# Experts' second product with W2 held and slots streamed, its rows turned back in the next expert

**Trace summary.** The page is one execution under the profiler, slowest core; times in us unless marked ns, Lnnn a source line. Parts: engine busy times, 40 slices in busy tenths (PEclk is TensorE's granted clock), DMA queues, the critical chain, the costliest instruction groups (busy, mean ns, idle before and its releaser), DMA issues.

```text
span 466.9 us, 8927 instructions
## 1 busy us (share of the span) xinstructions
PE 416.1 (89%) x2681; PEld 349.7 (75%) x2681; DVE 352.3 (75%) x1171; ACT 276.0 (59%) x682; POOL 183.9 (39%) x195
## 2 busy tenths in 40 slices
PE   1867999999989899999999999858888879989994
PEld 0634777777755699999999999457766778879773
DVE  5728989999774385586577577168998889989985
ACT  1748988888534365457447444216666378688670
POOL 5303244777787000000000000388885376566620
PEclk9987999999998599999999999959999999999999
DMA  9997000111000424734644520122100000000014
GB/s 260 243 366 253 1 1 2 51 54 48 31 20 27 149 90 148 236 99 153 225 131 165 176 93 29 59 81 61 36 19 2 1 0 3 1 0 0 1 41 141
DMA packets 34431, 40.79 MB, mean 87 GB/s; under 512 B 7630, under 2 KB 30182, under 8 KB 34264
## 3 DMA queue, kind: packets, MB, share of 16 engines
q1 hardware_dynamic: 29064, 32.41, 21.7%
q0 software_dynamic: 3728, 7.86, 5.1%
q10 hardware_dynamic: 1600, 0.05, 0.2%
HBM read 31.93 MB, written 11.53 MB: 93 GB/s over the span
## 4 chain that ended last, share of the span: by engine, by line
PE 57%; DVE 12%; issue 12%; POOL 10%; ACT 5%; DMA 3%; DVEq 1%; SPq 0%; POOLq 0%; ACTq 0%
PE bank L1608 6%; PE bank L1522 6%; POOL gath L499 6%; PE bank L1623 5%; PE bank L1788 5%; PE bank L1789 5%; PE bank L1790 5%; PE bank L1771 4%; PE bank L1772 4%; PE bank L1773 4%; PE bank L1596 3%; DVE yb L1406 2%; DVE xnT L1442 2%; POOL rstd L516 2%; PE bank L1593 2%
## 5 line engine op out<-in xcount | busy, mean ns | idle before, releaser
L499 POOL DMA_INDIRECT gath<-experts_dram,dest x32 | 34.2, 1067 | 155.2 <-DMA experts_dram<-y_sb 147.2
L1788 PE MATMUL bank<-w_hi,h_hi 128*128 128x256 f32 (+1 forms) x192 | 54.9, 286 | 0.0
L1789 PE MATMUL bank<-w_lo,h_hi 128*128 128x256 f32 (+1 forms) x192 | 53.8, 280 | 0.0
L1790 PE MATMUL bank<-w_hi,h_lo 128*128 128x256 f32 (+1 forms) x192 | 53.8, 280 | 0.0
L1623 PEld LDWEIGHTS bank<-v_aug,scratch 128*128 128x128 f32 x256 | 33.4, 191 | 14.4 <-issue 10.8
L741 ACT CAST w_hi<-w_raw 128x1024 fp32r<-128x1024 f32 x16 | 16.7, 1044 | 42.8 <-PE bank L1790 42.8
L1771 PE MATMUL bank<-xT_hi,w_hi 128*128 128x320 f32 x128 | 40.8, 319 | 1.1 <-issue 1.1
L749 ACT ACTIVATE h_ring<-bank,b_cur 128x320 f32<-128x320 f32 x64 | 33.0, 527 | 13.1 <-PE bank L1773 13.0
L1772 PE MATMUL bank<-xT_lo,w_hi 128*128 128x320 f32 x128 | 40.6, 317 | 0.0
L1773 PE MATMUL bank<-xT_hi,w_lo 128*128 128x320 f32 x128 | 40.5, 317 | 0.0
L510 POOL TENSOR_TENSOR hg_lo<-xnT,hg_hi 128x512 fp32r<-128x512 f32 x24 | 31.0, 1295 | 23.5 <-ACT hg_hi L780 23.5
(11 more groups left out here) (221 smaller groups left out, 1292.2 us busy)
## 6 DMA issues: line engine op xcount, KB each, us to landing
w_raw<-in_L_ffn_w SPq DMA_DIRECT2D x16, 1024.0 KB, 5.5
slots_dram<-zero_row POOLq DMA_DIRECT2D x1, 2560.0 KB, 14.9
xres<-in_x SPq DMA_DIRECT2D x4, 512.0 KB, 7.6
ctx_tok<-in_ctx SPq DMA_DIRECT2D x4, 512.0 KB, 8.4
xin<-slots_dram SPq DMA_DIRECT2D x8, 256.0 KB, 4.9
experts_dram<-y_sb SPq DMA_DIRECT2D x8, 256.0 KB, 2.6
wraw<-in_L_ffn_qweights SPq DMA_DIRECT2D x6, 256.0 KB, 10.7
out_x<-o_sb SPq DMA_DIRECT2D x3, 512.0 KB, 2.9
```

What stands on the lines that cost most here:

```text
L499: pool.indirect_dma_start(out=gath[:, b % 4, k, :], out_offset=None, in_=experts_dram[:, :], in_offset=bass.IndirectOffsetOnAxis(ap=dest[: ...
L1788: mm(dst, h_hi[:, f, ms], w2_hi[:, f, :], start=(f == 0), stop=False)
L1789: mm(dst, h_hi[:, f, ms], w2_lo[:, f, :], start=False, stop=False)
L1790: ins = mm(dst, h_lo[:, f, ms], w2_hi[:, f, :], start=False, stop=(f == FC - 1))
```

**Starting point.**

| what | value |
|---|---|
| median of 3 runs | 468.85 us (468.8 to 469.95) |
| profiled execution: time, span | 468.67 us, 466.9 us |
| TensorE / VectorE / ScalarE / GpSimd busy, share of the span | 89% / 75% / 59% / 39% |
| mean granted TensorE clock | 0.958 |
| chain that ended last: TensorE, VectorE, issue, GpSimd | 57%, 12%, 12%, 10% |
| L1277, the addition of b2, VectorE, 24 times | 422 ns each |
| L1771, idle TensorE ahead of it, put down to issue | 1.1 us in all |
| L499, gather on GpSimd, idle ahead of it, put down to the store of expert rows | 147.2 us |

**Task.**

```python
logits = xf @ gate_w + gate_b                       # 2048 tokens, 8 experts, top 2
C = int(1.25 * S / E)                               # the first 320 tokens of each expert
...
xin = x_pad[idx]                                    # 8 x 320 x 256
h = relu(einsum('ecd,edh->ech', xin, w1) + b1[:, None, :])   # hidden size 1024
out = einsum('ech,ehd->ecd', h, w2) + b2[:, None, :]
...                                                 # weighted, added back to the tokens
```

**Change tried.** The second product holds W2 and streams the 320 slots, with all 128-wide pieces of the hidden layer in the outer loop, so its result has features on partitions. VectorE adds b2 there, as a column. TensorE turns the result back into rows after the fourth piece of the next expert's first product, and ScalarE copies the rows out during that product's last three pieces. The next expert's slots are turned after the fourth piece of the second product. The loops over experts are unrolled, the rows of expert e-1 are stored in expert e, and b2 is loaded as 16 rows with other small vectors in place of a copy for each partition.

```diff
-            sp.dma_start(b2_row[:, :, :], b2.partition_broadcast(P)).then_inc(b2_in, 16)
...
+                    if f >= FC - MT and e >= 1:
+                        rows_out(e - 1, f - (FC - MT))
+            def rows_out(e, m):
+                if m == 0:
+                    act.wait_ge(y_turned, e + 1)
...
+                nc.scalar.copy(y_sb[0:n, e % 2, m, :], bank[4 + m // 2][0:n, at:at + D]).then_inc(row_ready, 1)
...
             def expert(e, j, follows=True):
                 hidden(e)
                 if follows:
                     slots_lo(e + 1, 1 - j)
                     w1_second(e + 1, 0)
-                if not first:
-                    dve.wait_ge(y_out[j], 16 * e - 16 * j)
-                result(e, j, 0)
-                if follows:
                     w1_second(e + 1, 1)
-                result(e, j, 1)
-                result(e, j, 2)
+                for c in range(DC):
+                    result(e, c)
...
+                vec.tensor_scalar(yT_sb[:, c, :], bank[6 + c][:, 0:CAP], cols[:, at:at + 1], None,
+                                  ALU.add).then_inc(yT_ready, 1)
...
+                    if f == 3 and e >= 1:
+                        turn_rows(e - 1)
+            def results(e):
...
+                for f in range(FC):
+                    pe.wait_ge(h_lo_ready, FC * e + (f + 1))
+                    pe.wait_ge(w2_lo_ready, 2 * e + (f // H2 + 1))
+                    for c in range(DC):
+                        dst, cs = bank[6 + c][:, 0:CAP], slice(c * P, (c + 1) * P)
+                        mm(dst, w2_hi[:, f, cs], h_hi[:, f, :], start=(f == 0), stop=False)
+                        mm(dst, w2_lo[:, f, cs], h_hi[:, f, :], start=False, stop=False)
+                        ins = mm(dst, w2_hi[:, f, cs], h_lo[:, f, :], start=False, stop=(f == FC - 1))
+                        if f == FC - 1:
+                            ins.then_inc(y_done, 1)
+                    if f == 3 and e + 1 < E:
+                        turn_slots(e + 1, (e + 1) % 2)
+            def turn_rows(e):
...
                 for m in range(MT):
                     n = P if m < MT - 1 else MTAIL
...
+                    for c in range(DC):
+                        at = m % 2 * D + c * P
+                        ins = turn(bank[4 + m // 2][0:n, at:at + P], yT_sb[:, c, m * P:m * P + n])
+                ins.then_inc(y_turned, 1)
...
+            for e in range(E):
+                hidden(e, e % 2, e == 0)
+                results(e)
+            turn_rows(E - 1)
```

More of the change, by code:

```diff
@@ L94, in mega_kernel @@
         wT_lo = sb("wT_lo", [P, NL, DC, D], F32R)
-        b2_row = sb("b2_row", [P, E, D])
         STRIP = P // (2 * DC)
@@ L113, in mega_kernel @@
             E * FC + (2 * NBLK + NL) * DC, E * FC + (2 * NBLK + NL) * DC + DC
-        NROWS = BV + DC
+        B2 = BV + DC
+        NROWS = B2 + E * DC
         rows = sb("rows", [NROWS, P])
@@ L210, in mega_kernel @@
         h_ring = place("h_ring", mixed + 8 * KB, [P, 4, CAP])
+        yT_sb = sb("yT_sb", [P, DC, CAP])
         H2 = FC // 2
@@ L254, in mega_kernel @@
         ctx_in = [sem(f"ctx_in{g}") for g in range(NG)]
-        gk_in, rows_in, router_in, attnw_in, ffnw_in, b2_in, biasrow_in = (
-            sem(n) for n in ("gk_in", "rows_in", "router_in", "attnw_in", "ffnw_in", "b2_in", "biasrow_in"))
+        gk_in, rows_in, router_in, attnw_in, ffnw_in, biasrow_in = (
+            sem(n) for n in ("gk_in", "rows_in", "router_in", "attnw_in", "ffnw_in", "biasrow_in"))
         q_in = sem("q_in")
@@ L292, in mega_kernel @@
         vtok_copied = sem("vtok_copied")
-        xin_turned, xT_hi_ready, xT_lo_ready, h_done, relu_ready, y_done, y_ready = (
-            sem(n) for n in ("xin_turned", "xT_hi_ready", "xT_lo_ready", "h_done", "relu_ready", "y_done", "y_ready"))
+        xin_turned, xT_hi_ready, xT_lo_ready, h_done, relu_ready, y_done, row_ready = (
+            sem(n) for n in ("xin_turned", "xT_hi_ready", "xT_lo_ready", "h_done", "relu_ready", "y_done", "row_ready"))
+        yT_ready, y_turned = sem("yT_ready"), sem("y_turned")
         h_hi_act, h_hi_dve, h_lo_ready = sem("h_hi_act"), sem("h_hi_dve"), sem("h_lo_ready")
@@ L323, in _ @@
                 sp.dma_start(ctx_tok[:, g * G:(g + 1) * G, :], cv[:, g * G:(g + 1) * G, :]).then_inc(ctx_in[g], 16)
-            for at, src in ((B1, b1), (GA, ln_gamma), (BE, ln_beta), (BI, biases)):
+            for at, src in ((B1, b1), (GA, ln_gamma), (BE, ln_beta), (BI, biases), (B2, b2)):
                 n = src.shape[0] * src.shape[1] // P
@@ L362, in store_rows @@
                 rows_e = experts_dram[bass.ds(e * CAP, CAP), :]
-                sp.wait_ge(y_ready, MT * e + MT)
+                sp.wait_ge(row_ready, MT * e + MT)
                 sp.dma_start(rows_e[0:(MT - 1) * P, :].rearrange("(m p) d -> p m d", p=P),
@@ L385, in expert @@
                     next_w2(e + 1)
+                if e >= 1:
+                    store_rows(e - 1, 1 - j)
                 if w1_too:
@@ L390, in expert @@
                     load_slots(e + 2, j)
[L391 to L397, removed]
+            for e in range(E):
+                expert(e, e % 2, slots=e + 2 < E, w1_too=e + 2 < E, w2_too=e + 1 < E)
+            store_rows(E - 1, (E - 1) % 2)
             ov = out.rearrange("t p d -> p t d")
@@ L738, in w2_first @@
                     else:
-                        act.wait_ge(y_done, MT * e)
+                        act.wait_ge(y_done, DC * e)
                 half = slice(k * H2, (k + 1) * H2)
@@ L755, in hidden @@
                         w2_first(e, 1)
+                    if f >= FC - MT and e >= 1:
[3 more added lines that the diff above has]
+                    act.wait_ge(y_turned, e + 1)
+                    if e >= 2:
+                        act.wait_ge(y_out[e % 2], 32 * (e // 2))
+                n = P if m < MT - 1 else MTAIL
+                at = m % 2 * D
+                nc.scalar.copy(y_sb[0:n, e % 2, m, :], bank[4 + m // 2][0:n, at:at + D]).then_inc(row_ready, 1)
             def expert(e, j, follows=True):
@@ L764, in _ @@
             slots_hi(0)
[L765 to L771, removed]
+            for e in range(E):
+                expert(e, e % 2, follows=e + 1 < E)
+            for m in range(MT):
+                rows_out(E - 1, m)
             def split_h(q, g, source):
@@ L1271, in hidden, with result, expert @@
                 second(FC - 1)
[L1273 to L1279, removed]
+            def result(e, c):
+                dve.wait_ge(y_done, DC * e + (c + 1))
+                if e >= 1:
+                    dve.wait_ge(y_turned, e)
+                at = B2 + DC * e + c
+                vec.tensor_scalar(yT_sb[:, c, :], bank[6 + c][:, 0:CAP], cols[:, at:at + 1], None,
+                                  ALU.add).then_inc(yT_ready, 1)
+            def expert(e, j, follows=True):
                 hidden(e)
@@ L1283, in expert @@
                     w1_second(e + 1, 0)
-                if not first:
-                    dve.wait_ge(y_out[j], 16 * e - 16 * j)
-                result(e, j, 0)
-                if follows:
                     w1_second(e + 1, 1)
-                result(e, j, 1)
-                result(e, j, 2)
-            dve.wait_ge(b2_in, 16)
+                for c in range(DC):
+                    result(e, c)
             slots_lo(0, 0)
[L1294 to L1299, removed]
+            for e in range(E - 1):
+                expert(e, e % 2)
             dve.wait_ge(w1_lo_ready, DC * E)
@@ L1578, in _ @@
                      gates_tok[:, k * NH:(k + 1) * NH, :].rearrange("p h b -> p (h b)")).then_inc(gates_turned, 1)
-            pe.wait_ge(rows_in, 96)
+            pe.wait_ge(rows_in, 112)
             turn(bank[6][:, 0:NROWS], rows[:, :], NROWS).then_inc(cols_turned, 1)
@@ L1754, in turn_slots @@
                         pe.wait_ge(xT_lo_ready, DC * e - DC + (c + 1))
+                        if c == 0 and e >= 2:
+                            pe.wait_ge(row_ready, MT * (e - 1))
                     for m in range(MT):
@@ L1774, in hidden @@
                     ins.then_inc(h_done, 1)
-            def results(e, j, first=False):
+                    if f == 3 and e >= 1:
+                        turn_rows(e - 1)
+            def results(e):
+                if e == 0:
+                    pe.wait_ge(rank_read, NB // 2)
+                else:
+                    pe.wait_ge(yT_ready, DC * e)
+                for f in range(FC):
[10 more added lines that the diff above has]
+                        turn_slots(e + 1, (e + 1) % 2)
@@ L1777, in results @@
+            def turn_rows(e):
+                pe.wait_ge(yT_ready, DC * e + DC)
+                pe.wait_ge(xT_lo_ready, DC * min(e + 1, E - 1) + DC)
+                if e >= 1:
+                    pe.wait_ge(row_ready, MT * e)
                 for m in range(MT):
                     n = P if m < MT - 1 else MTAIL
[L1779 to L1790, removed]
@@ L1791, in results @@
-                    ins.then_inc(y_done, 1)
```

(14 more changed lines are left out.)

**After the run.** Slower: a run takes 1.0% more time than it did.

The changed kernel took 473.44 us (median of four runs, 473.22 to 475.53), the kernel before 468.83 us beside it (468.32 to 469.95): a ratio of 1.0105, interval 1.0071 to 1.0139. It is slower by 4.6 us. The ratios in this document leave out slow executions, those more than 1.5% above the fastest of the same kernel, while the medians and ranges hold all, and in later measurements single executions of the unchanged kernel before lay anywhere from 468.4 to 479.0 us.

A forecast was written before the change was run, and what follows sets the result against it. The prediction took TensorE to have no gap of note in the expert stage. Products and turns -3.3 us, waits +3.5, tail +1.8, unrolling -0.6 summed to +1.4 us, 470.2 us, range 466.2 to 473.2.

The forecast's parts named there:

- the first one's pace: Second product in the expert stage: 48 products of 320 columns, 7.05 us instead of 8.55, giving back 1.5 us per expert.
- The six turns of result rows: Added TensorE work in each expert: 1.1 us, leaving a net gain of 0.4 us, over eight experts -3.3 us.
- A wait of 0.5 us: Ahead of each next expert's first product, as slots turn later and delay ScalarE and VectorE: seven times, +3.5 us.
- The tail behind the last product: Before the store the gather waits for: copies and turns of 3.3 us replace a 0.42 us addition, +1.8 us.
- Unrolling: Expert loops: may remove about half of the 1.1 us TensorE idled at "issue" ahead of the first product's line, -0.6 us.
- The way to the other side: Expert stage: slot chain ends before the product, no wait, 466.7 us; chance of faster by over 0.3% was 0.24.

**Why the prediction was wrong.**

The forecast was 470.2 us, slower by 1.4 us, with a range up to 473.2 us; measured were 473.44 us, slower by 4.6 us. The direction was right by luck: the forecast looked only at the experts and put the loss there, while the experts became faster by 2.9 us.

**The step that failed: the load of b2 was left out of the sum.** The change replaces a 1 MB load that gave each partition a copy of b2 by sixteen rows, and the forecast gave that no term. The main cause of the measured loss is the stage ahead of the experts, which is 8.2 us longer in the profiled execution; that one is some 2 us longer than the others. How it begins is shown: the quantized weights of the last layer, loaded behind b2, land earlier, so GpSimd scales them at 36.75 us instead of 39.76 us, together with VectorE's products of the gate maxima. Those took 1.09 us each instead of 0.68 us, and TensorE started 2.2 us later. With a wait that holds GpSimd until these products are done, the changed kernel shows 0.68 us again, TensorE starts 2.0 us earlier, and the kernel took 471.74 us. With the b2 load moved behind the other weights and nothing else touched, the kernel before shows the same 1.09 us. So this collision, and what causes it, is shown, and 2.2 us are what it costs at this place. The new experts with the b2 load kept in its old place were not run; holding GpSimd back stands in for that.

The Trainium skill, page SBUF — State Buffer, section Who interferes with whom, says that a VectorE instruction with two inputs in SBUF contends with a GpSimd instruction that reads SBUF; the trace agrees, 1.09 us against 0.68 us. Read beside the change, it would have asked which GpSimd work an earlier load lets start.

**What the collision doesn't explain.** Of the 8.2 us, 2.2 us are the collision itself, and about 1 us comes right behind it, where TensorE stays at half its clock until 46 us instead of 42 us. Even this is not bound to the collision: in a second trace of the unchanged kernel, without a collision, the clock came back only at 44.5 us. The other 5 us are TensorE at half its clock at 131 to 138 us and 145 to 152 us, where before it fell only at 147 us: eight value products took 6.09 us instead of 3.68 us, and the scatter behind the routing waited 2.67 us. These falls are not bound to the change. With GpSimd held back, the kernel before had them at 129 and 143 us in one traced execution, with its slots turned at 160.2 us; unchanged, in another, it had none until 157 us and turned them at 157.2 us. In each trace with a fall there, TensorE was in the small products of the quantized weights, the turns and the routing, with gaps of 0.7 us at most in the records. The Trainium skill, page TensorE: Matmul & The Clock Gate, section What's actually happening, says that the clock is gated by default and activity releases it; the rows show the two levels, but not what sets off a fall in a stretch that they record as busy nearly throughout. Whether the shift by 3 us makes the falls likelier is open.

How much of the 4.6 us belongs to the change is open too. Measured again, both on one chip, the changed kernel took 472.88 us and the kernel before 473.31 us, ratio 1.0011 (0.9963 to 1.0059), and the kernel before measured against itself gave 1.0107 (1.0037 to 1.0177). That fits what is shown of the change: some 2.5 us gained in the experts, by the means of four traces each, and 2.2 us lost in the collision, about nothing together. By this estimate nearly all of the 4.6 us lies in what moves between executions of one program, the clock's falls ahead of the experts above all; no run has shown that it follows from the change.

**The experts: right mechanism, terms mis-sized.** The stage was forecast 1.4 us longer and came out 2.9 us shorter, 136.3 instead of 139.2 us; in four traces of the new form it was 135.9 to 136.3 us, in four of the old form 138.2 to 139.2 us.

- The second product was to run at the first one's pace, 0.147 us for a product of 320 columns: right. From one expert's slot turns to the next now 16.33 us pass instead of 16.70 us.
- The six turns of result rows were priced at 1.1 us, as the slot turns: too much, they hold TensorE for 0.57 us. Over eight experts this is 4 us, nearly the whole error of this stage. Of the 0.5 us between the two, 0.33 us are idle weight loads of TensorE: among the six of the slot turns two stand idle for 0.17 us, each ahead of the tile with only 64 rows, while the six of the row turns, all of 128 rows, follow each other without a gap. Why they stand idle there was not tested.
- A wait of 0.5 us was forecast ahead of each next first product, since W1 is split later: right, and nearly in size. The chain of waits runs through that split, and TensorE's weight loads waited for it seven times, 2.9 us in all, where 3.5 us were forecast.
- The tail behind the last product was forecast as 3.3 us of adding, turning and copying, where one addition of 0.42 us lay before. It took 2.9 us, and the first addition still overlaps the last products: from the last product's end to the store it is 2.0 us more than before, turns included, where the forecast had 2.9 us with them.
- Unrolling was to gain half of the 1.1 us in which TensorE stood at "issue" ahead of the first product: wrong. All 1.1 us lie ahead of the first expert's product, once, and are there after the change too (1.09 us at 166.25 us).

The way to the other side that was named, no wait and 466.7 us, didn't come: the wait is there, and the stage gained all the same.

**What to carry to other kernels.**

A load that is dropped or shortened moves every load behind it in its queue: ask which engine starts earlier by that, and what it then runs beside. Price a turn from rows of the same shape: tiles of 64 rows and tiles of 128 rows cost differently here. Where the clock moves on its own, compare stages by their borders in several traces, and measure the unchanged program against itself before a difference of 1% is put down to a change.

**What the runs showed of the hardware.**

- GpSimd and VectorE on separate data slow each other: a VectorE cast of 128x128 went from 0.23 to 0.64 us, a two-input product of 128x512 from 0.68 to 1.09 us, and GpSimd's six scalings from 3.54 to 4.47 us.
- On one core alone, one program's executions reached from 468.4 to 479.0 us, and ahead of the experts TensorE's clock fell to half in different places of it: at 147 us in one traced execution, at 157 us in another, and at 129 us in one with a single wait added on GpSimd.
- At the start the clock's return moved as well, in one program: in two traces of the unchanged kernel TensorE's first product with the gate maxima came at 38.61 and 38.79 us, 0.2 us apart, and the clock was back at 41.7 us in the one and at 44.5 us in the other.
- Six turns held TensorE for 1.08 us where two of them load a tile of 64 rows, with 0.17 us idle ahead of each, and for 0.57 us where all six load 128 rows.
